# Four layers in one launch: score products on quarters of the array, one silu in the experts, gates a turn earlier, and three small banks in the last attention

### Which function is being tuned?

```python
# layer 0, attention: 16 heads of 8, four sets of queries, causal; its batch is 16, T is 256
att = einsum('bhqd,bhkd->bhqk', q, k) * scale          # once for each set of queries
att = softmax(where(causal, att, -inf), axis=-1)
y = einsum('bhqk,bhkd->bhqd', att, v)
# layer 0, MLP: 8 experts, the best 2 of each token
gate = minimum(gu[..., :I], LIMIT);  up = clip(gu[..., I:], -LIMIT, LIMIT)      # LIMIT 7.0
act = (up + 1.0) * gate * sigmoid(gate * ALPHA)                                 # ALPHA 1.702
# layer 1, MLP: input, weights and hidden go through a blockwise FP4 quantizer
h = silu(fp4_linear(x, w_gate)) * fp4_linear(x, w_up)
return fp4_linear(h, w_down)
# layer 3, attention: 16 heads of 8, one set of queries, no mask
```

### Which lines change?

1. In the causal attention each score matmul of 64 contraction rows and 128 outputs becomes two of 64 rows and 64 outputs (`side`), and a semaphore is counted up before each bank's matmuls.
2. The mask matmuls now cover only the two 64x64 triangles on the diagonal. The square above them (queries 0 to 63, keys 64 to 127) is masked inside the score product, by a 1 in otherwise unused rows of the packed queries and a large negative number in those of the packed keys.
3. In the experts, ScalarE's sigmoid becomes one silu of the same tile, and VectorE's products go from two to one; the factor 1/ALPHA goes into the router's weights.
4. In layer 1's MLP the products `in` (gates and ups) move from phase 1 to the end of phase 0, one turn earlier.
5. In the last attention the ring `misc` has three banks instead of one, and `to_act` one double bank instead of two; steps that used to be ordered by the single bank get waits of their own.
6. The orders of the first attention, the experts, layer 1's MLP and the last attention are new.

```diff
     "f1": [
-        (0, "stats"), (0, "centre"), (1, "in"), (0, "h"), (0, "top"), (1, "hidden"), (0, "unit"), (2, "out"),
-        (1, "top"), (1, "unit"), (2, "finish"), (0, "levels"), (0, "turned"), (1, "levels"), (1, "turned", 0),
+        (2, "out"), (0, "stats"), (0, "centre"), (1, "hidden"), (0, "h"), (0, "top"), (0, "unit"), (1, "top"),
+        (1, "unit"), (0, "levels"), (0, "turned"), (0, "in"), (2, "finish"), (1, "levels"), (1, "turned", 0),
         (1, "turned", 1)],
...
-        self.to_act = Ring(s, "to_act", 2, width=2)
-        self.misc = Ring(s, "misc", 1)
+        self.to_act = Ring(s, "to_act", 2 if a.kind == "causal" else 1, width=2)
+        self.misc = Ring(s, "misc", 1 if a.kind == "causal" else 3)
...
             elif kind == "q":
+                pe.wait_ge(self.misc.free, hT_written)
                 bank = misc.fill(pe)
...
-        for n, cols in enumerate((slice(0, P), slice(P // 2, P)) if which == 0 else (slice(0, P // 2), slice(0, P))):
+        for n in range(2):
+            cols = slice(64 * n, 64 * n + 64)
             for half in range(2):
                 r = slice(64 * half, 64 * half + 64)
-                out = bank[:, half * 512:(half + 1) * 512].rearrange("p (u k) -> p u k", u=units)[:, :, at + cols.start:at + cols.stop]
-                mm = pe.matmul(out, self.res["half_ident"][r, n, :],
-                               self.res["half_masks"][r, 2 * which + n:2 * which + n + 1, cols].broadcast_to([64, units, cols.stop - cols.start]),
+                out = bank[cols, half * 512:(half + 1) * 512].rearrange("p (u k) -> p u k", u=units)[:, :, at + cols.start:at + cols.stop]
+                mm = pe.matmul(out, self.res["half_ident"][r, n, cols],
+                               self.res["half_masks"][r, 2 * which + n:2 * which + n + 1, cols].broadcast_to([64, units, 64]),
                                start=False, stop=True, skip_group_check=True)
...
+    def side(self, pe):
+
+        if self.a.kind != "causal":
+            return P
+        pe.sem_inc(self.quartered, 1)
+        return P // 2
...
-                mm = pe.matmul(bank[:, c:c + w], self.qT[slot][r, row + u, qt * P:(qt + 1) * P],
-                               self.kT[slot][r, (row + u) // a.sets, 0:w], start=(u == 0), stop=True, skip_group_check=True)
+                for q in range(0, P, side):
+                    mm = pe.matmul(bank[q:q + side, c:c + w], self.qT[slot][r, row + u, qt * P + q:qt * P + q + side],
+                                   self.kT[slot][r, (row + u) // a.sets, 0:w], start=(u == 0), stop=True, skip_group_check=True)
...
-                out = bank[:, half * 512 + u * P:half * 512 + (u + units) * P].rearrange("p (u q) -> p u q", u=units)
-                mm = pe.matmul(out, self.kT[slot][r, head, keys], self.qT[slot][r, 4 * c + u:4 * c + u + units, queries],
-                               start=(u == 0), stop=True, skip_group_check=True)
+                for n in range(0, P, side):
+                    out = bank[n:n + side, half * 512 + u * P:half * 512 + (u + units) * P].rearrange("p (u q) -> p u q", u=units)
+                    mm = pe.matmul(out, self.kT[slot][r, head, keys.start + n:keys.start + n + side],
+                                   self.qT[slot][r, 4 * c + u:4 * c + u + units, queries],
+                                   start=(u == 0), stop=True, skip_group_check=True)
...
+                ins = pool.memset(self.packed_q[t][0:64, :, 6, 3 + t], 1.0)
...
+                ins = dve.memset(self.packed_k[t][64:P, :, 6, 3 + t], BIG)
...
-        return (Share(self.gates, turn, {1: 1}), Share(self.ups, turn, {1: 1}), Share(self.turned, turn, {1: QT}),
+        return (Share(self.gates, turn, {0: 1}), Share(self.ups, turn, {ups_in: 1}), Share(self.turned, turn, {1: QT}),
...
-            elif kind == "sigmoid":
+            elif kind == "lit":
                 e, = at
                 act.wait_ge(self.gates.free, shorted[e])
-                self.nc.scalar.activation(self.sig[e % self.DEEP][:, :, :], self.short[e % self.DEEP][:, :, :], ACT.Sigmoid,
-                                          bias=self.sig_bias[:, 0:1], scale=-self.ALPHA).then_inc(self.sig_ready, 1)
+                self.deep(act, self.hidden_ready, turn, k, e)
+                self.nc.scalar.activation(self.lit[e % self.DEEP][:, :, :], self.short[e % self.DEEP][:, :, :], ACT.Silu,
+                                          bias=self.lit_bias[:, 0:1], scale=-self.ALPHA).then_inc(self.lit_ready, 1)
...
-            elif kind == "lit":
+            elif kind == "hidden":
                 e, = at
                 dve.wait_ge(self.clamped, self.nth(turn, k, e))
-                dve.wait_ge(self.sig_ready, self.nth(turn, k, e))
-                dve.tensor_tensor(self.lit[e % DEEP][:, :, :], self.sig[e % DEEP][:, :, :], self.raised[e % DEEP][:, :, :],
-                                  ALU.mult).then_inc(self.lit_ready, 1)
-            elif kind == "hidden":
-                e, = at
                 dve.wait_ge(self.lit_ready, self.nth(turn, k, e))
                 self.deep(dve, self.downs.full, turn, k, e)
-
-                dve.scalar_tensor_tensor(out=self.hidden[e % DEEP][:, :, :], in0=self.short[e % DEEP][:, :, :], scalar=self.LIMIT,
-                                         in1=self.lit[e % DEEP][:, :, :], op0=ALU.subtract, op1=ALU.mult).then_inc(self.hidden_ready, 1)
+                dve.tensor_tensor(self.hidden[e % DEEP][:, :, :], self.lit[e % DEEP][:, :, :], self.raised[e % DEEP][:, :, :],
+                                  ALU.mult).then_inc(self.hidden_ready, 1)
```

More of the change, by code:

```diff
@@ L562 @@
     "f0": [
[L563 to L576, removed]
+        (1, "into", 0), (1, "up", 0), (0, "norm"), (1, "into", 1), (1, "gate", 0), (1, "clamp", 0), (0, "xhat"),
@@ new lines @@
+        (1, "up", 1), (1, "gate", 1), (1, "lit", 0), (1, "into", 2), (1, "lit", 1), (2, "down", 6),
+        (2, "combine", 6), (2, "down", 7), (1, "up", 2), (0, "hT"), (1, "hidden", 0), (1, "gate", 2), (1, "into", 3),
+        (1, "gate", 3), (1, "into", 4), (1, "clamp", 1), (0, "modulate"), (2, "combine", 7), (1, "lit", 2),
+        (1, "gate", 4), (1, "up", 3), (2, "finish"), (1, "lit", 3), (1, "lit", 4), (0, "logits"), (1, "hidden", 1),
+        (1, "up", 4), (1, "down", 0), (1, "clamp", 2), (1, "into", 5), (1, "clamp", 3), (1, "hidden", 2),
@@ new lines @@
+        (1, "combine", 0), (1, "down", 1), (1, "into", 6), (0, "logit"), (1, "gate", 5), (0, "places"),
+        (1, "hidden", 3), (0, "odds"), (1, "down", 2), (1, "combine", 1), (0, "weight"), (1, "down", 3),
+        (1, "lit", 5), (0, "weightT"), (1, "up", 5), (1, "gate", 6), (1, "up", 6), (1, "clamp", 4), (1, "hidden", 4),
+        (1, "clamp", 5), (1, "clamp", 6), (1, "combine", 2), (1, "into", 7), (1, "down", 4), (0, "weight_copy"),
+        (1, "lit", 6), (1, "combine", 3), (1, "up", 7), (1, "hidden", 5), (1, "gate", 7), (1, "lit", 7),
@@ L577 @@
+        (1, "hidden", 6), (1, "combine", 4), (1, "clamp", 7), (0, "biases"), (1, "down", 5), (1, "combine", 5),
+        (1, "hidden", 7), (0, "mixed")],
     "a1": [
@@ L611 @@
     "a0": [
[L612 to L631, removed]
@@ L632 @@
-        (1, "max", 1, 14), (2, "values", 21, 1, 13), (2, "values", 22, 1, 14), (2, "drain", 1, 3),
-        (2, "values", 23, 1, 15), (1, "max", 1, 15), (0, "ready"), (1, "parts", 1)],
-    "a3": [
[L635 to L644, removed]
@@ new lines @@
+        (2, "exp", 0, 0), (1, "max", 0, 0), (0, "norm"), (2, "exp", 0, 1), (3, "turn", 1, 3), (2, "drain", 0, 0),
+        (2, "values", 0, 0, 0), (2, "exp", 0, 2), (1, "max", 0, 1), (2, "values", 1, 0, 1), (2, "maxT", 1),
+        (1, "max", 0, 2), (2, "exp", 0, 3), (3, "outT", 1), (2, "values", 2, 0, 2), (1, "max", 0, 3),
+        (2, "turn", 0, 0), (2, "exp", 0, 4), (2, "spread", 1), (0, "xhat"), (2, "exp", 0, 5), (2, "drain", 0, 1),
+        (1, "max", 0, 4), (3, "out", 1), (2, "values", 3, 0, 3), (0, "hT"), (1, "max", 0, 5), (0, "q", 0),
@@ new lines @@
+        (2, "exp", 0, 6), (2, "values", 4, 0, 4), (0, "mid", 0), (1, "max", 0, 6), (2, "drain", 0, 2),
+        (2, "values", 5, 0, 5), (2, "turn", 0, 1), (1, "max", 0, 7), (2, "exp", 0, 7), (2, "exp", 1, 0),
+        (2, "turn", 0, 2), (1, "parts", 0), (1, "max", 1, 0), (2, "values", 6, 0, 6), (2, "values", 7, 0, 7),
+        (2, "drain", 0, 3), (1, "maxT", 0), (2, "exp", 1, 1), (1, "max", 1, 1), (0, "kv", 0), (2, "values", 8, 1, 0),
+        (2, "exp", 1, 2), (1, "max", 1, 2), (0, "qpack", 0, 0), (2, "exp", 1, 3), (2, "values", 9, 1, 1),
@@ new lines @@
+        (2, "turn", 0, 3), (1, "max", 1, 3), (2, "values", 10, 1, 2), (2, "exp", 1, 4), (0, "kpack", 0),
+        (1, "spread", 0), (2, "exp", 1, 5), (2, "drain", 1, 0), (1, "max", 1, 4), (2, "values", 11, 1, 3),
+        (0, "q", 1), (2, "exp", 1, 6), (1, "max", 1, 5), (0, "mid", 1), (0, "qpack", 0, 1), (2, "values", 12, 1, 4),
+        (2, "outT", 0), (2, "exp", 1, 7), (1, "max", 1, 6), (2, "values", 13, 1, 5), (2, "out", 0), (2, "exp", 1, 8),
```

(81 more changed lines are left out.)

### What does the profiler show before the change?

One profiled execution on the slowest core, in us unless ns is written; L12 is line 12 of the kernel. 1 busy time (PEld: TensorE's weight loads), 2 busy tenths in 40 slices (PEclk: granted clock), 3 DMA queues, 4 the chain that ended last, 5 costly groups with the idle time before them and its releaser, 6 DMA issues. The chain is left out here.

```text
span 4104.2 us, 89655 instructions
## 1 busy us (share of the span) xinstructions
PE 3413.5 (83%) x35845; PEld 2394.4 (58%) x35845; DVE 3046.9 (74%) x7163; ACT 2149.4 (52%) x4384; POOL 380.8 (9%) x340
## 2 busy tenths in 40 slices
PE   5899999999899989999984556899779987677776
PEld 3555555555688857777762344566556665444444
DVE  4777777777599956666657867788568886688867
ACT  2566666666677735454443333677337772244431
POOL 1000000000000000000000001333123320100000
PEclk8999999999999979999996778999989999788889
DMA  3000000000100010000000000000000000000000
GB/s 105 3 4 4 4 3 4 4 4 4 38 1 1 1 37 2 1 2 1 2 2 15 1 24 5 12 1 2 14 6 2 1 2 4 17 3 3 3 2 21
DMA packets 30889, 37.25 MB, mean 9 GB/s; under 512 B 14457, under 2 KB 24721, under 8 KB 29201
## 3 DMA queue, kind: packets, MB, share of 16 engines
q1 hardware_dynamic: 30480, 31.55, 2.5%
HBM read 27.39 MB, written 2.18 MB: 7 GB/s over the span
## 5 line engine op out<-in xcount | busy, mean ns | idle before, releaser
L1025 DVE TENSOR_REDUCE a_row_max<-a_to_dve_bank 128x4 f32<-128x1024 f32 (+1 forms) x512 | 625.4, 1221 | 145.5 <-PE a_to_dve_bank L814 130.7
L916 ACT ACTIVATE res_arena<-a_to_act_bank 128x1024 f32<-128x1024 f32 x384 | 384.7, 1024 | 228.5 <-PE a_to_act_bank L814 112.0
L832 PE MATMUL a_to_dve_bank<-a_kT,a_qT 64*128 64x256 bf16 (+1 forms) x2560 | 213.5, 264 | 66.9 <-DVE a_row_max L1025 61.7
L3163 ACT ACTIVATE w_probs<-w_scores_bank,w_shift,w_inverse 128x128 f32<-128x128 f32 x512 | 191.4, 481 | 131.8 <-DVE w_shift L3274 131.8
L870 PE MATMUL a_outs<-res_arena,a_v 128*32 128x128 f32 x6144 | 247.5, 287 | 1.2 <-ACT a_featured L925 0.9
L1665 ACT ACTIVATE a_probs<-a_scores_bank,a_shift 128x256 f32<-128x256 f32 (+1 forms) x512 | 211.8, 458 | 69.3 <-DVE a_shift L1722 69.3
L1675 ACT COPY a_probsT<-a_turned_bank 128x512 f32<-128x512 f32 x192 | 117.3, 611 | 245.3 <-PE a_turned_bank L1589 245.2
L3191 POOL TENSOR_TENSOR w_inverse<-w_total,w_power 128x16 f32<-128x16 f32 x64 | 184.5, 2901 | 442.4 <-DVE w_total L3237 442.3
L851 PE MATMUL a_to_act_bank<-a_qT,a_kT 64*128 64x128 bf16 (+1 forms) x1792 | 202.4, 303 | 4.5 <-DMA a_qT<-a_maxT 3.7
L870 PEld LDWEIGHTS a_outs<-res_arena,a_v 128*32 128x32 f32 x6144 | 153.5, 112 | 80.9 <-issue 54.6
L907 ACT COPY a_qT<-a_to_act_bank 128x2048 bf16<-128x2048 bf16 (+1 forms) x96 | 151.7, 1581 | 70.1 <-PE a_to_act_bank L762 70.0
(11 more groups left out here) (399 smaller groups left out, 8636.8 us busy)
## 6 DMA issues: line engine op xcount, KB each, us to landing
res_gate<-gates SPq DMA_DIRECT2D x8, 1024.0 KB, 7.3
a_qT<-a_maxT SPq DMA_DIRECT2D x192, 8.0 KB
a_qT<-a_maxT SPq DMA_DIRECT2D x192, 2.0 KB
res_arena<-in_L_gate_up SPq DMA_DIRECT2D x1, 2048.0 KB
res_arena<-mod_rows SPq DMA_DIRECT2D x1, 2048.0 KB, 9.5
out<-res_x SPq DMA_DIRECT2D x1, 2048.0 KB, 8.7
cst_wmod<-in_L_wmod SPq DMA_DIRECT2D x4, 384.0 KB, 4.5
res_arena<-in_L_w SPq DMA_DIRECT2D x1, 1536.0 KB, 6.9
```

Of the source, the lines that this page charges most:

```text
L832: mm = pe.matmul(bank[:, c:c + w], self.qT[slot][r, row + u, qt * P:(qt + 1) * P], self.kT[slot][r, (row + u) // a.sets, 0:w], start=(u == ...
L916: to_act.emptied(self.nc.scalar.activation(self.probs[exps % 4][:, :, :].rearrange("p a q -> p (a q)"), bank[:, :], ACT.Exp, scale=self.a. ...
L1025: to_dve.emptied(dve.tensor_reduce(self.row_max[:, qt, :, row:row + units], bank[:, :].rearrange("p (a u k) -> p a u k", a=2, u=units), AX ...
L3163: ins = self.nc.scalar.activation(self.probs[t][:, c, g, :], scored[:, at_bank:at_bank + P], ACT.Exp, bias=self.shift[:, t, c, g:g + 1], s ...
```

### How long did it take before?

| | before |
|---|---|
| time, median of 3 runs | 4095.95 us (4093.57 to 4104.13) |
| the profiled execution: its time, its span | 4106.04 us, 4104.2 us |
| TensorE matmul busy | 3413.5 us (83%), 35,845 instructions |
| TensorE weight load busy | 2394.4 us (58%) |
| VectorE busy | 3046.9 us (74%) |
| ScalarE busy | 2149.4 us (52%) |
| mean granted TensorE clock | 0.925 of full speed |

### Faster or slower?

New time over old: 0.9733, so faster.

The change made the kernel faster: 3989.9 us (median of 4, 3981.3 to 3997.2) against 4099.3 us for the kernel before, a ratio of 0.9733 with a 95% interval of 0.9714 to 0.9752, or 109 us. The profiled executions have spans of 4104.2 us before and 3985.6 us after, 118.6 us apart.

| stage | before | after | difference |
|---|---|---|---|
| first attention | 1035.3 | 958.8 | -76.5 |
| experts | 401.5 | 402.7 | +1.2 |
| layer 1 attention (not touched) | 696.7 | 695.9 | -0.8 |
| layer 1 MLP | 237.8 | 226.6 | -11.2 |
| layer 2, five stages (not touched) | 1122.3 | 1117.2 | -5.1 |

A forecast was written before the change was run, and what follows sets the result against it. TensorE was taken to set the first attention's pace, TensorE and VectorE the experts'. Gains of 80, 10, 18 and 18 us sum to 126 us off 4096, giving 3970 us, range 3895 to 4045.

The forecast's parts named there:

- the largest term: First attention: fewer streamed mask columns on quarters save 5 us a turn, 80 us over 16 turns.
- the 56.8 busy us: First attention: TensorE sets the pace, busy 56.8 us of a turn of 61.4 us, VectorE 47.0.
- 16,384 columns are 7.0 us of TensorE per turn, of which I take 5: First attention: masks stream 8,192 columns instead of 24,576, at 0.43 ns per column of a pair; 5 us a turn kept.
- Four quarters do run side by side: First attention: quarters overlap as halves do; otherwise 7 us a turn more, about 4160 us; slower had chance 0.07.
- the three things that the forecast named as keeping some of it: First attention: doubled matmuls of the shortest products, semaphore before each bank, VectorE's single maxima buffer; 5 of 7.0 us remain.
- 10 us forecast: Experts: one VectorE product of 5.4 us dropped, TensorE's work unchanged; 0.6 us a turn, 10 us.
- relief for one of two tight engines: Experts: TensorE 23.2 and VectorE 22.8 of 23.9 us; less VectorE work saves 0.6 us a turn.
- The two table loads of 1.28 us each, forecast as possible: Experts: silu beside the router's sigmoid may cost table loads on ScalarE, which has 6.7 us to spare.
- Layer 1's MLP: 18 us forecast: Quantized MLP: moving the early product a turn ahead gives about 1.1 us a turn, 18 us.
- VectorE's wait of 1.23 us for the early product: Quantized MLP: VectorE works 11.5 of 13.7 us and waits 1.23 us; the move gives about 1.1 us a turn.
- The last attention: 18 us forecast: Last attention: VectorE and TensorE below 80% busy; three small banks, less the second exponential bank, give perhaps 18 us.

### Why the prediction came out as it did

The forecast was 3970 us and the measured time 3989.9, with 126 us forecast and 109 measured. The direction and most of the size are right, but the sum was reached by a wrong split, and its closeness is partly luck: the largest term came near its stage's gain although about half of that gain has a cause that the forecast did not have.

**The main cause.** The first attention gave 76.5 of the 118.6 us between the two profiled spans, and it has two causes of about equal weight. With the order of before and the new products, that stage took 996.4 us; with the new order and the products of before, 992.1; with neither 1035.3, with both 958.8. So the new order is worth 38 to 43 us and the quartered products with small masks 33 to 39. The forecast gave all of its 80 us for this stage to the masks' columns and nothing to the order. That 80 stands beside 76.5 is luck: the part that it was worked out for gave only 33 to 39.

**What the order does.** In the old order TensorE waited in each turn for VectorE's parts of the row maxima (1.8 us) and for other products of VectorE, 4.6 us in all. In eleven of fourteen steady turns its granted clock then fell to the lower level (0.50 to 0.60 in the 3 us behind the longest wait), and nearly all of these turns took about 61.3 us; the three without this dip took 59.8. With only the order new, TensorE waited 2.1 us, the clock stayed at 1.00 and a turn took 57.9 us. So the clock is the smaller part of what the order gives: 1.5 us in eleven turns are 17 us of the 43, an estimate from these turns, and the rest goes with the shorter waits. Why three turns had no dip after the same waits is not shown. The forecast had read the 56.8 busy us as work; some 1.5 of them were the same work at the lower clock.

**The step "16,384 columns are 7.0 us of TensorE per turn, of which I take 5".** Four quarters do run side by side: 8 quarters of a bank took 0.41 us and 4 halves 0.39. At equal order and clock TensorE's busy time fell from 55.7 to about 50.5 us, 5.2 instead of 7.0, but the turn only from 57.9 to 55.6, 2.3 instead of 5. Where the other 1.8 us of busy time stayed is not shown. Of the three things that the forecast named as keeping some of it, one was wrong: the doubled short products cost next to nothing (in a bank of maxima the mask products began 0.22 us after the first quarter, and 0.23 after the first half, in the median). The semaphore count was right: without it the kernel took 3966.5 us, 23 less. VectorE's maxima were right and the largest: with each reduction taken over half of the keys, and so cut from 1.22 to 0.69 us, TensorE's products unchanged, the turn fell to 50.9 us and the kernel to 3902.5. The Trainium skill, "TensorEngine Tiling (Array Packing)", section "PSUM Bottleneck", says that tiling speeds up TensorE but not the emptying of PSUM, which may then be the bottleneck. These runs agree: with the maxima shortened alone the turn fell by 4.7 us.

**What the forecast did not see: why the scores are quartered at all.** By columns, small masks on halved scores should do as well. They did not: with halved scores and small masks a turn took 57.8 us, as with the wide masks, although the halves with wide masks stream 16,384 columns a turn more. What the trace shows in place of the gain is the change of shape: the mask's weight load waited 0.21 us in most banks where the shape changed from 64x128 to 64x64, 7.2 us of weight-load waits a turn, and the mask products began 0.32 us after a bank's first score product instead of 0.23. With quarters, where scores and masks have one shape, they began after 0.22. Quarters with wide masks were not tried, so this reason for them is read from the traces and the three kernels together. The Trainium skill, "TensorEngine Tiling (Array Packing)", section "Key Properties", says that a change of tiling mode drains TensorE. The trace agrees in that the weight load behind such a change waited 0.21 us.

**The experts: 10 us forecast, none found** (402.7 us against 401.5). The step that failed is that relief for one of two tight engines would shorten the turn by 0.6 us. VectorE went from 22.8 to 18.5 us and the turn stayed at 24.0, with TensorE busy 23.1 of them; TensorE waited 0.9 us a turn for VectorE, where it had waited 0.6. The two table loads of 1.28 us each, forecast as possible, appear in every turn; in the turn looked at, TensorE's matmuls run on without a gap through them. That TensorE alone sets this turn was not tried on the chip; it is read from the two traces.

**Layer 1's MLP: 18 us forecast, 11.2 found.** The forecast was that VectorE's wait of 1.23 us for the early product would go in every turn. It went in two of the 16 turns, and over the stage it fell from 26.9 to 21.0 us, 5.9 instead of 18. The product moved to a place right after TensorE has idled 4.2 us, and the gates run there at a granted clock of 0.50. In most turns the ups ran at it too: in one of 13.3 us they took 2.43 us, and the wait was 1.21. In two steady turns the clock was back at 1.00 before the ups; these took 1.35 us, the wait was gone as forecast and the turn took 12.1 us. The other half of the gain was not in the forecast: VectorE's wait for GpSimd's part of the layer norm fell from 5.9 to 0.4 us, because the new order puts the hidden product between the two steps. The two waits make 11.4 us, the whole of the gain; this is read from the two traces, and no run undid this part of the change.

**The last attention: 18 us forecast, 24.4 found.** The new rings and the new order belong together: with the old rings under the new order the kernel took 4090.4 us, 100 more than the change, and worse in this stage than the old order on those rings (511.7 against 435.5 us). The old order on the new rings was not tried, so how the 24.4 us divide is open.

### What carries over to other kernels?

Read a busy time together with the granted clock of its stretch before pricing it as work, and look at what a reordering does to the waits of the busiest engine and to the clock behind them. When matmuls of two shapes follow each other bank after bank, give them one shape, even at twice the instructions. Removing work from an engine that is not alone at its limit pays only down to the next limit: in the experts that was nothing, in the first attention the turn fell by 2.3 us where TensorE's work fell by 5.2.

### What did the runs show of the hardware?

The weight load of a 64x64 mask behind 64x128 score products waited 0.21 us, or 0.10 where eight shorter products came before it; behind score products of its own shape it waited 0.01 us or not at all (medians over the banks of maxima). A bare semaphore count on TensorE before each of 768 banks cost 23 us, 30 ns a bank. Sixteen 64x64 quarters of 128 columns were issued in the time of eight 64x128 halves: the mask products behind them began 0.22 and 0.23 us after the first. The same wait of TensorE, 1.8 us at the same step, was followed by a granted clock of 0.50 to 0.60 in eleven of fourteen turns and by 1.00 in the other three.
